# Layer 1 of a two-layer convolution and attention kernel: the depthwise convolution of two of its twelve units moved from TensorE to GpSimd

### Which function is being tuned?

```python
B, CIN, H, W = 8, 512, 32, 32; DIM, HEADS = 8, 64; INNER = 512; G = 3 * HEADS
qkv = jnp.einsum('oc,bchw->bohw', w_qkv, x)                 # 1536 channels
y = jax.lax.conv_general_dilated(qkv, w_dw, window_strides=(1, 1), padding=[(2, 2), (2, 2)],
        dimension_numbers=('NCHW', 'OIHW', 'NCHW'), feature_group_count=3 * INNER)   # 5x5, depthwise
agg = jnp.einsum('gok,bgkhw->bgohw', w_pw, y.reshape(B, G, DIM, H, W)).reshape(B, 3 * INNER, H, W)
qkv_ms = jnp.concatenate([qkv, agg], axis=1)
# per group of 24 channels: relu(q), relu(k), v; v1 = v with a row of ones
vk = jnp.einsum('bhdn,bhen->bhde', v1, k)
out = jnp.einsum('bhde,bhen->bhdn', vk, q)
out = out[:, :, :-1] / (out[:, :, -1:] + EPS_ATT)
out = jnp.einsum('oc,bchw->bohw', w_proj, out)              # then batch norm, and x is added
```

### What was edited?

- The units come in another order (`ORDER`): K of group 2 (unit 6) and K of group 3 (unit 9) are first, then units 0, 1, 2, 3, 4, 5, 7, 8, 10, 11.
- Units 6 and 9 have no convolution on TensorE. ScalarE stores their qkv to HBM, GpSimd loads one image at a time and makes the 25 taps: one product for the middle tap and, for each of the other 24, a product into a scratch tile and an addition into the sum, each waiting for the one before. The sum goes to HBM, and SyncE loads it when the point step needs it: unit 6's during place 8 of the new order (counted from 0), unit 9's during place 11, the last.
- There is one input tile, one sum and one product tile on GpSimd, so the next image is loaded when the last tap of this one is done.
- GpSimd no longer clears band edges (VectorE does, with memsets), nor stores K and the attention (ScalarE's queue does).
- The K tile before its store has one buffer in place of two. The blocks of the pointwise weights are made for one unit at a time, in two buffers.

```diff
+    ORDER = [3 * j + kind for j, kind in ((2, K), (3, K), (0, K), (0, V), (0, Q), (1, K), (1, V), (1, Q), (2, V), (2, Q), (3, V), (3, Q))]
+    POOLED = [6, 9]
+    BANDED = [u for u in ORDER if u not in POOLED]
+    place = {u: p for p, u in enumerate(ORDER)}
+    point_at = {u: place[u] + 1 for u in BANDED}
+    point_at.update({6: 8, 9: 11})
...
-        pwb = sb("w_pointwise_blocks", [P, UN, P])
+        pwb = sb("w_pointwise_blocks", [P, 2, P])
+        pwc = sb("w_pointwise", [P, UN, D1])
+        pwn = sb("w_pointwise_natural", [P, len(POOLED), D1])
+        turned_mask = sb("turned_mask", [P, HPT])
...
-        kT = [sb(f"k_relu_t{i}", [P, NB, P]) for i in range(2)]
+        dw = sb("w_depthwise1", [P, len(POOLED), TAPS])
+        gin = sb("pool_in", [P, N])
+        acc = sb("pool_acc", [P, N])
+        product = sb("pool_product", [P, N])
+        kT = sb("k_relu_t", [P, NB, P])
...
+            for v in ORDER:
+                if point_at[v] == p and b < B:
+                    seq.append(("point", v, b))
...
+        def cv_of(u, b):
+            return int(u in POOLED) if u in shared else b % 2
+
+        cv_former, cv_user = {}, {}
+        for key in points:
+            cv_former[key] = cv_user.get(cv_of(*key[1:]))
+            cv_user[cv_of(*key[1:])] = key
...
-                def clear_edges(m):
-
-                    pool.wait_ge(tap_in[m % TBUF], 64 * (m // TBUF + 1))
-                    edges = tap[m % TBUF][:].rearrange("p h (t k) -> p (h t) k", k=BAND)[:, :, SIDE - 2:SIDE + 2]
-                    nc.gpsimd.tensor_tensor(edges, edges, inside[:].unsqueeze(1).broadcast_to([P, 20, 4]),
-                                            ALU.mult).then_inc(tap_cut, 1)
-
-                def store_k(half, j, b):
-                    n = 16 * j + 8 * half + b
-                    pool.wait_ge(act_evac, act_no[("point", 3 * j, b) if half else ("turn", 3 * j, b)] + 1)
-                    pool.dma_start(io["k_scr"][half, j, b], kT[n % 2][:].rearrange("p i c -> p (i c)")).then_inc(k_stored[n % 2], 16)
-
-                def store_att(half, j, b):
-                    key = ("back", half, j, b)
-                    n = back_no[key]
-                    pool.wait_ge(dve_evac, dve_no[key] + 1)
-                    pool.dma_start(io["att_high"][b, :, half * HT + j, :], ah[n % 2][:]).then_inc(a_stored[n % 2], 16)
-                    pool.dma_start(io["att_low"][b, :, half * HT + j, :], al[n % 2][:]).then_inc(a_stored[n % 2], 16)
-
-                pool.wait_ge(blocks, 1)
-                for c in range(TBUF):
-                    clear_edges(c)
-                for u in range(UN + 1):
-                    for b in range(B + 2):
-                        for key in step(u, b):
-                            if key[0] == "turn" and key[1] % 3 == K:
-                                store_k(0, key[1] // 3, key[2])
-                            elif key[0] == "point" and key[1] % 3 == K:
-                                store_k(1, key[1] // 3, key[2])
-                            elif key[0] == "back":
-                                store_att(*key[1:])
-                    for c in range(CHUNKS):
-                        m = CHUNKS * u + c + TBUF
-                        if m < CHUNKS * UN:
-                            clear_edges(m)
-                for i in range(2):
-                    pool.wait_ge(a_stored[i], 32 * len(back_keys) // 2)
+                ch = Chain(pool, pool_steps, 0, 0)
+
+                def load(i):
+
+                    if i >= len(POOLED) * B:
+                        return
+                    g, b = i // B, i % B
+                    pool.wait_ge(raw_out[b % 2], 16 * (4 * g + b // 2 + 1))
+                    pool.dma_start(gin[:], io["pool_in"][g, b]).then_inc(pool_in, 16)
+
+                def mac(g, i, t):
+
+                    dy, dx = t // 5 - 2, t % 5 - 2
+                    y0, y1, x0, x1 = max(0, -dy), SIDE - max(0, dy), max(0, -dx), SIDE - max(0, dx)
+                    src = pixels(gin[:])[:, y0 + dy:y1 + dy, x0 + dx:x1 + dx]
+                    part = pixels(acc[:])[:, y0:y1, x0:x1]
+                    if t == TAPS // 2:
+                        ch.wait()
+                        ch.done(nc.gpsimd.tensor_scalar(acc[:], gin[:], dw[:, g, t:t + 1], None, ALU.mult))
+                        return
+                    scaled = pixels(product[:])[:, y0:y1, x0:x1]
+                    ch.wait()
+                    ch.done(nc.gpsimd.tensor_scalar(scaled, src, dw[:, g, t:t + 1], None, ALU.mult))
+                    ch.wait()
+                    ch.done(nc.gpsimd.tensor_tensor(part, part, scaled, ALU.add))
+
+                pool.wait_ge(dw_in, 16)
+                load(0)
+                for i in range(len(POOLED) * B):
+                    g, b = i // B, i % B
+                    pool.wait_ge(pool_in, 16 * (i + 1))
+                    if i > 0:
+                        pool.wait_ge(pool_out, 16 * i)
+                    for n, t in enumerate([TAPS // 2] + [t for t in range(TAPS) if t != TAPS // 2]):
+                        mac(g, i, t)
+                    ch.wait()
+                    load(i + 1)
+                    pool.dma_start(io["pool_out"][g, b], acc[:]).then_inc(pool_out, 16)
+                pool.wait_ge(pool_out, 16 * len(POOLED) * B)
...
+                def load_pooled(u, b):
+                    i = B * POOLED.index(u) + b
+                    sp.wait_ge(pool_out, 16 * (i + 1))
+                    former = cv_former["point", u, b]
+                    if former is not None:
+                        sp.wait_ge(x_ready, ring[former] + 1)
+                    sp.dma_start(cv[cv_of(u, b)][:], io["pool_out"][i // B, b]).then_inc(pool_back, 16)
...
+                        for v in POOLED:
+                            if point_at[v] == p:
+                                for ahead in ((0, 1) if b == 0 else (b + 1,)):
+                                    if ahead < B:
+                                        load_pooled(v, ahead)
...
+                    if u in POOLED:
+                        pe.wait_ge(pool_back, 16 * (B * POOLED.index(u) + b + 1))
+                    else:
+                        pe.wait_ge(cv_made, B * BANDED.index(u) + b + 1)
...
+                        if uu in POOLED:
+                            act.wait_ge(raw_out[bb % 2], 16 * (4 * POOLED.index(uu) + bb // 2 + 1))
+                        else:
+                            act.wait_ge(img_made, B * BANDED.index(uu) + bb + 1)
...
+                    if u in POOLED:
+                        act.wait_ge(act_evac, act_no[key] + 1)
+                        act.dma_start(io["pool_in"][POOLED.index(u), b], raw[b % 2][:]).then_inc(raw_out[b % 2], 16)
+
+                def store_k(key):
+                    n = k_no[key]
+                    act.wait_ge(act_evac, act_no[key] + 1)
+                    dst = io["k_scr"][int(key[0] == "point"), key[1] // 3, key[2]]
+                    act.dma_start(dst, kT[:].rearrange("p i c -> p (i c)")).then_inc(k_stored, 16)
+
+                def store_att(n):
+                    half, j, b = back_keys[n][1:]
+                    act.wait_ge(dve_evac, dve_no[back_keys[n]] + 1)
+                    act.dma_start(io["att_high"][b, :, half * HT + j, :], ah[n % 2][:]).then_inc(a_stored[n % 2], 16)
+                    act.dma_start(io["att_low"][b, :, half * HT + j, :], al[n % 2][:]).then_inc(a_stored[n % 2], 16)
 
                 def to_k(key, n):
 
                     act.wait_ge(x_ready, ring[key] + 1)
-                    if n >= 2:
-                        act.wait_ge(k_stored[n % 2], 16 * (n // 2))
-                    nc.scalar.activation(kT[n % 2][:].rearrange("p i c -> p (i c)"), flat(slot(key)[:]), ACT.Relu).then_inc(act_evac, 1)
+                    if n >= 1:
+                        act.wait_ge(k_stored, 16 * n)
+                    nc.scalar.activation(kT[:].rearrange("p i c -> p (i c)"), flat(slot(key)[:]), ACT.Relu).then_inc(act_evac, 1)
...
+                    if n >= 1:
+                        store_att(n - 1)
...
+                def clear_edges(m):
+
+                    dve.wait_ge(tap_in[m % TBUF], 64 * (m // TBUF + 1))
+                    cols = tap[m % TBUF][:].rearrange("p h (t k) -> p (h t) k", k=BAND)
+                    for g in range(4):
+                        lo = SIDE - 2 * (g % 2)
+                        last = nc.vector.memset(cols[32 * g:32 * (g + 1), :, lo:lo + 2], 0.0)
+                    last.then_inc(tap_cut, 1)
...
+                def block(u):
+                    n = blocks_of.index(u)
+                    if n >= 2:
+                        dve.wait_ge(x_ready, ring["point", blocks_of[n - 2], B - 1] + 1)
+                    rows, heads = (pwn[:, POOLED.index(u), :], mask[:, P:VK]) if u in POOLED else (pwc[:, u, :], turned_mask[:])
+                    nc.vector.tensor_tensor(
+                        pwb[:, n % 2, :].rearrange("p (h d) -> p h d", d=D1),
```

(137 more changed lines are left out.)

108 lines of the change are left out of this document (53 added, 55 removed).

### What does the profiler show before the change?

The page is one execution under the profiler, slowest core; times in us unless marked ns, Lnnn a source line. Parts: engine busy times, 40 slices in busy tenths (PEclk is TensorE's granted clock), DMA queues, the critical chain, the costliest instruction groups (busy, mean ns, idle before and its releaser), DMA issues. The chain is left out here.

```text
span 3861.5 us, 72992 instructions
## 1 busy us (share of the span) xinstructions
PE 3420.9 (89%) x29584; PEld 2056.8 (53%) x29584; DVE 2084.5 (54%) x2899; ACT 1600.8 (41%) x1584; POOL 1298.8 (34%) x1040
## 2 busy tenths in 40 slices
PE   6999967888888888889699999999999999969991
PEld 3444424444444444445367766776667667744440
DVE  5666657787877878887222543255324633441114
ACT  4232316766666766677122332233223322311114
POOL 3010117888887878889100011001001100000001
PEclk9999978999999999999899999999999999989995
DMA  5333231112222121221687677668766786432337
GB/s 198 130 146 125 98 137 56 46 60 90 70 87 94 45 106 56 96 76 45 217 304 245 254 253 257 244 237 272 272 219 227 274 283 218 156 109 92 104 120 315
DMA packets 200300, 621.08 MB, mean 161 GB/s; under 512 B 22517, under 2 KB 78453, under 8 KB 172329
## 3 DMA queue, kind: packets, MB, share of 16 engines
q1 hardware_dynamic: 172032, 517.51, 38.6%
q0 software_dynamic: 27584, 98.57, 6.7%
q10 hardware_dynamic: 360, 0.37, 0.0%
HBM read 446.14 MB, written 169.86 MB: 160 GB/s over the span
## 5 line engine op out<-in xcount | busy, mean ns | idle before, releaser
L587 POOL TENSOR_TENSOR exp_lo<-exp 128x1024 bf16<-128x1024 f32 x512 | 1015.0, 2010 | 217.4 <-ACT exp L843 216.8
L898 DVE TENSOR_REDUCE max_parts<-ps_s 128x1 f32<-128x512 f32 x1024 | 655.2, 682 | 203.0 <-PE ps_s L678 195.9
L843 ACT ACTIVATE exp<-ps_x,score_scale 128x1024 f32<-128x1024 f32 x512 | 558.7, 1108 | 133.1 <-PE ps_x L700 124.8
L1253 PE MATMUL ps_x<-x_pair,w_qkv_high 128*128 128x512 f16 x1536 | 460.8, 382 | 32.6 <-DMA x_pair<-x_low 29.6
L678 PE MATMUL ps_s<-k_int,q_int 128*128 128x512 bf16 x1024 | 357.7, 400 | 82.0 <-DVE max_parts L898 51.6
L1284 PE MATMUL ps_x<-rows_of_x,tap_band 64*64 64x256 f32 x7680 | 427.4, 380 | 0.9 <-issue 0.9
L1476 DVE STREAM_TRANSPOSE conv<-conv_of_x 128x1024 f32<-128x1024 f32 x96 | 185.0, 1928 | 399.4 <-ACT conv_of_x L1410 397.4
L700 PE MATMUL ps_x<-q_int,k_int 128*128 128x512 bf16 x1024 | 321.7, 397 | 79.4 <-ACT x_high_stage L818 38.9
L1464 DVE STREAM_TRANSPOSE rows_of_x<-qkv 128x1024 f32<-128x1024 f32 x96 | 190.3, 1982 | 357.4 <-ACT qkv L1368 243.7
L1284 PEld LDWEIGHTS ps_x<-rows_of_x,tap_band 64*64 64x64 f32 x7680 | 318.0, 133 | 107.0 <-issue 4.7
L716 PE MATMUL ps_o<-v_int,exp 128*128 128x65 bf16 x4096 | 329.0, 196 | 40.8 <-DVE o_t L929 35.9
(11 more groups left out here) (156 smaller groups left out, 5274.3 us busy)
## 6 DMA issues: line engine op xcount, KB each, us to landing
x_pair<-x_high SPq DMA_DIRECT2D x96, 1024.0 KB, 5.1
x_pair<-x_low SPq DMA_DIRECT2D x96, 1024.0 KB, 8.1
tap_band<-tap_table_scr SPq DMA_DIRECT2D x384, 170.0 KB, 3.5
qk_scr<-qkv_stage SPq DMA_DIRECT2D x64, 512.0 KB, 2.6
k_relu_t_scr<-k_relu_t POOLq DMA_DIRECT2D x64, 512.0 KB, 7.3
k_relu_t_back<-k_relu_t_scr SPq DMA_DIRECT2D x64, 512.0 KB, 7.7
v_scr<-qkv_stage SPq DMA_DIRECT2D x32, 512.0 KB, 2.6
q_pair<-qk_scr SPq DMA_DIRECT2D x32, 512.0 KB, 4.6
```

Of the source, the lines that this page charges most:

```text
L587: nc.gpsimd.tensor_tensor(ex_lo[j][:], ex[j][:], ex[j][:].bitcast(BF16)[:, 1::2], ALU.subtract).then_inc(lo_made, 1)
L843: nc.scalar.activation(ex[j][:], flat(xslot(b, key, first)[:]), ACT.Exp, scale=keep["score_scale"][:]).then_inc(x_evac, 1)
L898: nc.vector.tensor_reduce(part[h % 2][:, u // 2, u % 2:u % 2 + 1], ps_s[u % 2][:], AX.X, ALU.max).then_inc(s_max, 1)
L1253: last = nc.tensor.matmul(slot(key)[:, half, :], wt[u % 2][:, t, :], xt[m % 2][:, t, half * HALF:(half + 1) * HALF], start=(t == 0 and i = ...
```

### What were the times without the change?

| | before |
|---|---|
| median of 3 runs | 3861.43 us (3856.21 to 3870.67) |
| the profiled execution | 3863.29 us, span 3861.5 us |
| TensorE busy (matmul) | 3420.9 us, 89% of the span |
| VectorE busy | 2084.5 us, 54% |
| ScalarE busy | 1600.8 us, 41% |
| GpSimd busy | 1298.8 us, 34% |
| mean granted clock of TensorE | 0.959 |
| DMA, mean over the span | 161 GB/s |

### Faster or slower?

The kernel now needs 18.8% more time.

| | before | after |
|---|---|---|
| median | 3859.0 us (3856.21 to 3870.67) | 4591.56 us (4576.96 to 4595.47) |
| ratio | | 1.1885, 95% interval 1.1848 to 1.1921 |
| span of the profiled execution | 3861.5 us | 4588.7 us |
| TensorE busy (matmul) | 3420.9 us | 3366.2 us |
| GpSimd busy | 1298.8 us | 3097.0 us |

The account below looks back on a forecast made before the run. TensorE was taken to bound layer 1: 71 us of convolution removed, 27 us given back, so 44 us gained and 3817 us if GpSimd is in time. Predicted 3822 us, range 3795 to 4020.

Parts of the forecast that it names:

- Two units less on TensorE: Layer 1 on TensorE: the convolution costs 427.4 us for twelve units, 35.6 us each; two fewer remove 71 us.
- GpSimd's pace decides: Layer 1: GpSimd starts at about 1905 us, last image due some 1370 us later, 86 us for each of 16.
- the budget: Time GpSimd may take per image to be ready for the last place: 86 us for each of 16.
- A product with a scalar is nearer to a memset than to an addition: GpSimd's 25 products per image: 22 us if like a memset, 47 us if like an addition; nearer the memset thought likely.
- 24 additions make 45 us: GpSimd's 24 clipped additions per image, 22,692 elements: 45 us.
- My slope: GpSimd addition price, between full tiles of 2010 ns and 80 elements of 319 ns: 176 ns plus 1.79 ns an element.
- The chain of waits, the store and the load: GpSimd per image: about 4 us for the chain of waits, 8 us for storing, loading and no overlap.
- The other side: GpSimd product at 1.79 ns an element: images end some 230 us late, TensorE stands for unit 9; slower had chance 0.37.
- my own upper price of 104 us an image: Top of the forecast 79 to 104 us for one image on GpSimd; about 84 us was thought likely.
- Two K units without a convolution between them: Places 0 and 1: waits for x, K stores and one K buffer, steps at least about 9 us; 27 us taken off.
- the sum without GpSimd's lateness: Whole kernel if GpSimd is in time: a gain of 44 us, giving 3817 us.

### Why was the prediction wrong?

**The main cause.** The kernel went from 3859.0 to 4591.6 us because GpSimd needs 132.8 us for the convolution of one image of one unit, and TensorE, which takes its steps in a fixed order, stands in the last of the twelve places (a place is the turn of one unit in the order) until all sixteen (two units of eight images) are done. With 9 taps of 25 on GpSimd and nothing else changed an image took 54.8 us and the kernel 3895.2 us: the pace alone is worth 696 of the 733 us. TensorE waited 701.8 us in all for these sums, 606.3 of them in the last place and 86.9 in the place where the first unit's eighth sum is due. The dates fit: in the nine-tap kernel the last image's sum is wanted at about 3358 us (its last place begins at 3258 us, and its eighth step begins 99.7 us later), with all taps GpSimd has it at 1926.8 + 16 x 132.8 = 4052 us, 694 us later. A third point lies on the same line: products as an operation of two tiles brought an image to 110.9 us and the kernel to 4227.5 us, 364 us less for 16 x 21.9 us and a start 10 us earlier.

Step by step:

- **Two units less on TensorE take 71 us of convolution off its path.** Right: it lost 73.6 us of busy time.
- **GpSimd's pace decides, with about 86 us for an image.** Right as a mechanism, and the budget was about right: the nine-tap kernel leaves (3358 - 1920) / 16 = 90 us.
- **A product with a scalar is nearer to a memset than to an addition: 22 to 47 us for 25 of them.** This is the step that failed. It was 66.8 us. No row of the kernel before had this operation, so I bounded it by a memset of 951 ns below and an operation of two tiles of 2010 ns above, and named no price above that. It lies far above: 2851 ns (median) for a tile of 1024 elements. To be in time a product could cost (90 - 52.9 - 4.4 - 8.7) / 25 = 0.96 us, with the other terms as measured: only the memset's price would have done. The trace of the kernel before held a hint: GpSimd's copy of 60 elements in 32 partitions, with one input, took 496 ns, more than the 319 ns of its product of two tiles with 80 elements in 128 partitions.

```profile
L361 POOL COPY tap_table<-w_depthwise 32x60 f32<-32x60 f32 x20 | 9.0, 496 | 0.1
```

  The Trainium skill, "GPSIMD Engine Reference", section "Engine selection", calls an operation with one input roughly line-rate on GpSimd. These runs don't agree for a product with a scalar, at 2.5 to 2.9 us for 900 to 1024 elements with the scalar from SBUF or from the instruction, where the product of two tiles of 930 elements took 1.74 us.
- **24 additions make 45 us.** Too low: 52.9 us, 2.20 us each. My slope had at its upper end a subtraction with a bf16 input and output and at its lower end a small product; these are fp32 additions, with 2.0 ns an element between 900 and 992 elements against my 1.79. Whether the type or the operation makes the difference no run shows.
- **The chain of waits, the store and the load make 12 us an image.** Right: 4.4 us of gaps and 8.7 us between images.
- **The other side, an image at 100 us or more, ending at about 4050 us with TensorE standing in the last place.** Its mechanism is what happened, at 132.8 us in place of 100; its size was too small by the same product price. The range ended at 4020 us, below this rival, and below what my own upper price of 104 us an image gives (3817 + 16 x 104 - 1370 = 4111 us).
- **Two K units without a convolution between them give back 27 us.** Too low. In the nine-tap kernel the first three K places take 87.2, 73.2 and 94.7 us, 255.1 us in all; the first place before took 103.3. That is 151.8 us for two K places, where TensorE's own work in one is some 50 us (eight steps of 5.2 us for qkv and 1.04 us for the transposes): 52 us lost. Over these places the changed kernel's DMA engines are 94% busy at 354 GB/s, TensorE waits for x (over all of layer 1, 67.9 us with nine taps against 29.6 before) and ScalarE for its single K buffer; no run separates the two.
- **Nothing was said of the edge clears on VectorE, nor of the wait for the sums' load.** The clears look free, 92 ns each on an engine with idle time. Put into the kernel before alone they cost 44 us, 3905.4 against 3861.7 us, because they wait for a DMA in the queue of the engine whose next transpose TensorE wants. So the sum without GpSimd's lateness, 3817 us, was off as well: 3895 us measured, 35 us slower than before. 35.3 + 71.2 = 106.5 us were given back by the rest of the change: 52 us are the two K units, 9 boundaries behind a convolution at 4.0 us are 36 us (an estimate from the 44 us over eleven), and 17.4 us are the two waits for the load of a sum that had long been ready, 8.7 us at the start of each place that uses sums. The sizes come from different runs, so that they add up within 1 us is partly luck.

The rival that GpSimd's access to SBUF slows the others, or is slowed by them, is out for the instructions that run here: its product of 930 elements takes 2624 ns while VectorE is 53% busy and 2622 ns while it is 8% busy, and VectorE's transposes take 1984 ns after and 1982 before. The Trainium skill, "SBUF — State Buffer", section "Who interferes with whom", states that a VectorE instruction with at most one SBUF input and outside its two-port modes doesn't contend with GpSimd; for the transposes the trace agrees, by these numbers.

Moving one unit only, the cautious form of the same idea, was in time on GpSimd and yet took 3900.1 us against 3859.8. With the last three edge clears of each unit moved behind the first four images of the next it took 3862.9 against 3861.7 us. So 35.6 us of TensorE's work bought nothing: the K unit without a convolution gave some 21 us back (its place took 82.0 us and the next 92.2, together 71 us more than the first place before, for 50 us of work), the wait for the first sum's load 8.8 us, and some 7 us stay open.

### What carries over to other kernels?

When work moves to an engine in the background, its time for one item must be below (date wanted - date of start) / items, and a price that no row shows must be measured first: one run of the single operation would have settled this case. The price of an operation of two tiles is no upper bound for one of a tile and a scalar on GpSimd. And an operation that waits for a DMA must not stand in an engine's queue ahead of what the critical engine wants next: three groups of four memsets in the wrong place of VectorE's order, at each of ten boundaries between units, cost 37 us, as much as the whole convolution of one unit saved.

### What did the hardware show that I had not expected?

- On GpSimd a product of a tile and a scalar is slower than a product of two tiles, for the same data: 930 fp32 elements in 128 partitions took 2631 ns with the scalar read from SBUF, 2556 ns with a constant, and 1741 ns as a product of two tiles whose second repeats one element.
- An addition of two full tiles of that size took 2173 to 2184 ns, more than the 1741 ns of the product with a repeated operand. Whether the repeated operand or the product makes the difference no run shows.
- While TensorE stood for GpSimd and was busy for 10 to 20% of the time or less, its granted clock in the slices was 0.5, the lower of its two levels (1.2 of 2.4 GHz). Between the waits this cost nothing, as GpSimd's next sum came later in any case; behind the last wait, over 4060 to 4150 us, the clock was 0.98.
